# Selective scan: the product u x B made by GpSimd from broadcast rows of B, in place of TensorE's products with a diagonal of B

**Trace summary.** One profiled execution on the slowest core, in us unless ns is written; L12 is line 12 of the kernel. 1 busy time (PEld: TensorE's weight loads), 2 busy tenths in 40 slices (PEclk: granted clock), 3 DMA queues, 4 the chain that ended last, 5 costly groups with the idle time before them and its releaser, 6 DMA issues. The chain is left out here.

```text
span 8753.9 us, 109130 instructions
## 1 busy us (share of the span) xinstructions
PE 7379.0 (84%) x38548; PEld 3089.9 (35%) x38548; DVE 5697.6 (65%) x8970; ACT 4427.0 (51%) x5608; POOL 440.2 (5%) x889
## 2 busy tenths in 40 slices
PE   5666999898699989949979595979998799899799
PEld 4442222343422224426634242422223333343344
DVE  6765999443499954429965453669996677654755
ACT  7883777534367763343333333337774356533032
POOL 0000000000100000001100000010000111100000
PEclk7786999999899999959989797979999799999999
DMA  0001000110100001001212020230001200021633
GB/s 11 1 1 46 17 19 12 39 39 21 36 23 20 16 30 39 30 7 66 70 40 63 24 64 4 67 65 20 19 9 57 75 20 22 21 95 62 162 88 96
DMA packets 279051, 353.86 MB, mean 40 GB/s; under 512 B 116032, under 2 KB 150976, under 8 KB 277248
## 3 DMA queue, kind: packets, MB, share of 16 engines
q1 hardware_dynamic: 278544, 347.24, 13.5%
HBM read 313.52 MB, written 31.98 MB: 39 GB/s over the span
## 5 line engine op out<-in xcount | busy, mean ns | idle before, releaser
L1254 DVE TENSOR_REDUCE a_halves<-a_ring 128x1 f32<-128x512 f32 (+3 forms) x3840 | 2316.6, 656 | 290.7 <-PE a_ring L1090 189.1
L1238 ACT ACTIVATE a_prob<-a_s_ps 128x1024 f32<-128x1024 f32 (+3 forms) x1920 | 1801.5, 980 | 674.7 <-PE a_s_ps L1127 669.7
L1090 PE MATMUL a_ring<-a_ks,a_qs 51*128 51x512 bf16 (+3 forms) x3840 | 1239.5, 384 | 103.3 <-DVE a_halves L1254 57.4
L519 ACT ACTIVATE m_gated<-m_gate_ps,m_ba 128x512 f32<-128x512 f32 x896 | 615.1, 687 | 1189.7 <-PE m_gate_ps L452 1139.6
L472 PE MATMUL m_out_ps<-m_hid,m_wd 128*128 128x512 f32 x2048 | 1039.6, 596 | 0.0
L1143 PE MATMUL a_o_ps<-a_prob,v 128*9 128x512 f32 (+3 forms) x7680 | 973.2, 589 | 2.9 <-ACT a_prob L1238 1.4
L1127 PE MATMUL a_s_ps<-a_qs,a_ks 51*128 51x512 bf16 (+3 forms) x3840 | 811.5, 375 | 106.2 <-ACT a_prob L1238 77.4
L1090 PEld LDWEIGHTS a_ring<-a_ks,a_qs 51*128 51x128 bf16 x3840 | 297.8, 94 | 1089.0 <-DVE a_halves L1254 885.8
L660 DVE TENSOR_TENSOR m_hid<-m_gated,m_wide 128x512 f32<-128x512 f32 x512 | 354.6, 693 | 497.6 <-PE m_out_ps L472 488.0
L647 DVE SCALAR_TENSOR_TENSOR m_hid<-m_up_ps,m_bb,m_gated 128x512 f32<-128x512 f32 x384 | 288.2, 751 | 483.8 <-PE m_up_ps L457 403.6
L457 PE MATMUL m_up_ps<-xn,m_wb 128*128 128x512 f32 x1024 | 527.1, 596 | 24.6 <-DVE m_hid L647 24.6
(11 more groups left out here) (463 smaller groups left out, 9271.9 us busy)
## 6 DMA issues: line engine op xcount, KB each, us to landing
m_wide<-m_in_dram SPq DMA_DIRECT2D x768, 128.0 KB, 2.9
m_wide<-m_in_dram SPq DMA_DIRECT2D x256, 256.0 KB, 3.2
s_cn<-c_rows SPq DMA_DIRECT2D x64, 512.0 KB, 3.6
heads<-i_part SPq DMA_DIRECT2D x192, 128.0 KB, 1.7
a_qs<-heads SPq DMA_DIRECT2D x768, 32.0 KB
a_ks<-heads SPq DMA_DIRECT2D x768, 32.0 KB
l_vs<-l_v_rows SPq DMA_DIRECT2D x64, 256.0 KB
l_gs<-l_g_rows SPq DMA_DIRECT2D x64, 256.0 KB, 8.0
```

The costliest lines, as they stand in the source:

```text
L519: nc.scalar.activation(gated[0:part, u % (2 if glu else HELD), :], gate_ps[0:part, u % 2, :], ACT.Silu if glu else ACT.Relu, bias=bias).th ...
L1090: mm = nc.tensor.matmul(ring[:, (use + i) % 3, 0:keys], qs[rows, g, pair, q * 128:(q + 1) * 128], ks[rows, g, pair, kh * TB:kh * TB + keys ...
L1238: nc.scalar.activation(prob[:, step % 4, 2 * pair:2 * pair + 2, off:TB], s_ps[:, use % 2, :, off:TB], ACT.Exp, scale=SCALE).then_inc(s.s_r ...
L1254: V.reduce_max(halves[:, q // 4, j * 4 + q % 4, kh:kh + 1], ring[:, use % 3, 0:keys], AX.X).then_inc(s.ring_read, 1)
```

**Timings so far.**

| | us |
|---|---|
| median of 3 runs | 8757.01 (8748.76 to 8759.6) |
| the profiled execution's own time | 8755.64 |
| its span, first to last instruction | 8753.9 |

**Task.**

```python
def _selective_scan(x, delta, Bm, Cm, A):
    h0 = jnp.zeros((x.shape[0], A.shape[0], A.shape[1]), x.dtype)

    def step(h, inp):
        xt, dt, bt, ct = inp
        A_bar = jnp.exp(dt[..., None] * A)
        h = A_bar * h + (dt * xt)[..., None] * bt[:, None, :]
        y = jnp.einsum('ben,bn->be', h, ct)
        return (h, y)
...
A = -jnp.exp(A_log)
delta = jax.nn.softplus(x @ wd1.T @ wd2.T + wd2_b)
Bm = x @ wb.T
Cm = x @ wc.T
y = _selective_scan(x, delta, Bm, Cm, A)
```

**Modification.** GpSimd now multiplies u, where it lies in SBUF, by a row of B, once for each item, and writes the result `bu` to SBUF; the scan reads it there. B is made in the same form as C, stored to DRAM, and each of its rows is broadcast to 128 partitions by a DMA, as those of C are. The diagonals, the turned u, and TensorE's eight products for each item go away. `bu` and the rows of B and C have three buffers each.

```diff
-    N, NT, CHUNKS = 16, 2, SEQ // 128
+def selective_scan(nc, name, u, xc, delta, a_log, w_b, w_c, b_dram, c_dram):
+    N, NT = 16, 2
     PER, ITEMS = N * NT, BATCH * N * NT
-    TURN_AT = (10, 20)
-    Y_BANK, BU_BANK = 0, 4
+    HELD = 3
+    Y_BANK, C_BANK, B_BANK = 0, 4, 6
...
         ident = sb("ident", [128, 128])
-        wc = sb("wc", [128, NT, 32])
-        wb = sb("wb", [128, NT, N])
+        wbc = sb("wbc", [128, 2, NT, 32])
         a_col = sb("a_col", [128, NT, N])
-        b_tok = sb("b_tok", [128, BATCH * CHUNKS, N])
-        diag = sb("diag", [128, 2, CHUNKS, 128])
-        ut = sb("ut", [128, 2, NT, SEQ])
+        rows = sb("rows", [128, 2, SEQ])
         decay = sb("decay", [128, 2, SEQ])
+        bu = sb("bu", [128, HELD, SEQ])
         hs = sb("hs", [128, SEQ])
         hc = sb("hc", [128, 2, SEQ])
-        cn = sb("cn", [128, 2, SEQ])
-        s = semaphores(nc, name, "zeroed a_load loads consts a_step c_ps c_read c_saved b_ps b_read turned turned_read "
-                                 "diag_ready decay_ready bu_ready state hc_ready summed y_read cn_even cn_odd")
+        bn = sb("bn", [128, HELD, SEQ])
+        cn = sb("cn", [128, HELD, SEQ])
+        s = semaphores(nc, name, "zeroed a_load loads consts a_step b_ps c_ps b_read c_read b_saved c_saved decay_ready "
+                                 "bu_ready state hc_ready summed y_read bn0 bn1 bn2 cn0 cn1 cn2")
+        b_loaded, c_loaded = (s.bn0, s.bn1, s.bn2), (s.cn0, s.cn1, s.cn2)
...
         @block.sync
         def _(sp):
             sp.dma_start(a_col[:], a_log.rearrange("(t p) n -> p t n", p=128)).then_inc(s.a_load, 16)
+            sp.wait_ge(s.zeroed, 1)
             with nc.allow_non_contiguous_dma("16 values per row"):
-                sp.dma_start(wb[:], w_b.rearrange("(t p) n -> p t n", p=128)).then_inc(s.loads, 16)
-                sp.wait_ge(s.zeroed, 1)
-                sp.dma_start(wc[:, :, 0:N], w_c.rearrange("(t p) n -> p t n", p=128)).then_inc(s.loads, 16)
-            sp.wait_ge(s.c_read, 1)
-            for b in range(BATCH):
-                sp.dma_start(c_dram[b], hs[32 * b:32 * b + N, :]).then_inc(s.c_saved, 16)
-            sp.wait_ge(s.c_saved, 16 * BATCH)
+                for i, w in enumerate((w_b, w_c)):
+                    sp.dma_start(wbc[:, i, :, 0:N], w.rearrange("(t p) n -> p t n", p=128)).then_inc(s.loads, 16)
+            for i, (read, to, saved) in enumerate(((s.b_read, b_dram, s.b_saved), (s.c_read, c_dram, s.c_saved))):
+                sp.wait_ge(read, 1)
+                for b in range(BATCH):
+                    sp.dma_start(to[b], rows[32 * b:32 * b + N, i, :]).then_inc(saved, 16)
             for m in range(BATCH * N):
-                if m >= 2:
-                    sp.wait_ge(s.hc_ready, NT * (m - 1))
                 b, n = divmod(m, N)
-                sp.dma_start(cn[:, m % 2, :], c_dram[b, n:n + 1, :].to_broadcast([128, SEQ])).then_inc(
-                    s.cn_odd if m % 2 else s.cn_even, 16)
+                if m == 0:
+                    sp.wait_ge(s.b_saved, 16 * BATCH)
+                if m >= HELD:
+                    sp.wait_ge(s.bu_ready, NT * (m - HELD + 1))
+                sp.dma_start(bn[:, m % HELD, :], b_dram[b, n:n + 1, :].to_broadcast([128, SEQ])).then_inc(
+                    b_loaded[m % HELD], 16)
+                if m == 0:
+                    sp.wait_ge(s.c_saved, 16 * BATCH)
+                if m >= HELD:
+                    sp.wait_ge(s.hc_ready, NT * (m - HELD + 1))
+                sp.dma_start(cn[:, m % HELD, :], c_dram[b, n:n + 1, :].to_broadcast([128, SEQ])).then_inc(
+                    c_loaded[m % HELD], 16)
 
         @block.gpsimd
         def _(pool):
-            pool.memset(wc[:], 0.0).then_inc(s.zeroed, 1)
+            pool.memset(wbc[:], 0.0).then_inc(s.zeroed, 1)
             pool.memset(ident[:], 0.0).then_inc(s.consts, 1)
             pool.wait_ge(s.consts, 1)
             pool.affine_select(out=ident[:], in_=ident[:], compare_op=ALU.not_equal, fill=1.0, base=0,
                                pattern=[[-1, 128]], channel_multiplier=1).then_inc(s.consts, 1)
-            pool.wait_ge(s.b_read, 1)
-            for m in range(BATCH * N):
-                b, n = divmod(m, N)
-                if m >= 2:
-                    pool.wait_ge(s.bu_ready, NT * (m - 1))
-                pool.affine_select(out=diag[:, m % 2],
-                                   in_=b_tok[:, b * CHUNKS:(b + 1) * CHUNKS, n:n + 1].to_broadcast([128, CHUNKS, 128]),
-                                   compare_op=ALU.is_equal, fill=0.0, base=0, pattern=[[0, CHUNKS], [-1, 128]],
-                                   channel_multiplier=1).then_inc(s.diag_ready, 1)
+            for k in range(ITEMS):
+                b, n, t, tok = place(k)
+                m = k // NT
+                if t == 0:
+                    pool.wait_ge(b_loaded[m % HELD], 16 * (m // HELD + 1))
+                if k >= HELD:
+                    pool.wait_ge(s.state, k - HELD + 1)
+                nc.gpsimd.tensor_tensor(bu[:, k % HELD], u[t][:, tok], bn[:, m % HELD], ALU.mult).then_inc(s.bu_ready, 1)
 
         @block.tensor
         def _(pe):
             pe.wait_ge(s.loads, 32)
-            for h in range(2):
-                for k in range(NT):
-                    for b in range(BATCH):
-                        mm = nc.tensor.matmul(ps[32 * b:32 * b + 32, BU_BANK + h, :], wc[:, k, :],
-                                              xc[k][:, b * SEQ + h * TB:b * SEQ + (h + 1) * TB],
-                                              start=(k == 0), stop=(k == NT - 1), skip_group_check=True)
-            mm.then_inc(s.c_ps, 1)
-            for c in range(BATCH * CHUNKS):
-                for k in range(NT):
-                    mm = nc.tensor.matmul(ps[:, BU_BANK + 2, c * N:(c + 1) * N], xc[k][:, c * 128:(c + 1) * 128],
-                                          wb[:, k, :], start=(c == 0 and k == 0), stop=(k == NT - 1),
-                                          skip_group_check=True)
-            mm.then_inc(s.b_ps, 1)
+            for i, (bank, done) in enumerate(((B_BANK, s.b_ps), (C_BANK, s.c_ps))):
+                for h in range(2):
+                    for k in range(NT):
+                        for b in range(BATCH):
+                            mm = nc.tensor.matmul(ps[32 * b:32 * b + 32, bank + h, :], wbc[:, i, k, :],
+                                                  xc[k][:, b * SEQ + h * TB:b * SEQ + (h + 1) * TB],
+                                                  start=(k == 0), stop=(k == NT - 1), skip_group_check=True)
+                mm.then_inc(done, 1)
             pe.wait_ge(s.consts, 2)
-            def turn(b, t, bank):
-                for c in range(CHUNKS):
-                    mm = nc.tensor.transpose(ps[:, bank + c // 4, c % 4 * 128:(c % 4 + 1) * 128],
-                                             u[t][:, (b * CHUNKS + c) * 128:(b * CHUNKS + c + 1) * 128], ident[:])
-                mm.then_inc(s.turned, 1)
-            def spread(k):
-                b, n, t, _ = place(k)
-                j = turn_of(k)
-                if j is not None:
-                    pe.wait_ge(s.state, k - 1)
-                    turn(b + 1, j % NT, turn_bank(k))
-                    pe.wait_ge(s.state, k)
-                elif turn_of(k - 1) is not None and k:
-                    pe.wait_ge(s.turned_read, NT + turn_of(k - 1) + 1)
-                elif k >= 2:
-                    pe.wait_ge(s.state, k - 1)
-                if k % PER == 0:
-                    pe.wait_ge(s.turned_read, NT * (b + 1))
-                pe.wait_ge(s.diag_ready, k // NT + 1)
-                bank = bu_bank(k)
-                for c in range(CHUNKS):
-                    mm = nc.tensor.matmul(ps[:, bank + c // 4, c % 4 * 128:(c % 4 + 1) * 128],
-                                          ut[:, b % 2, t, c * 128:(c + 1) * 128], diag[:, k // NT % 2, c, :],
-                                          start=True, stop=True, skip_group_check=True)
-                mm.then_inc(s.bu_ready, 1)
-            for t in range(NT):
-                turn(0, t, Y_BANK + 2 * t)
-            pe.wait_ge(s.c_read, 1)
-            pe.wait_ge(s.b_read, 1)
-            spread(0)
-            spread(1)
             for k in range(ITEMS):
                 b, n, t, _ = place(k)
-                if k + 2 < ITEMS:
-                    spread(k + 2)
                 pe.wait_ge(s.hc_ready, k + 1)
-                if n == 0:
-                    if b == 0:
-                        pe.wait_ge(s.turned_read, NT)
-                    else:
-                        pe.wait_ge(s.y_read, NT * (b - 1) + t + 1)
+                if n == 0 and b:
+                    pe.wait_ge(s.y_read, NT * (b - 1) + t + 1)
                 for j in range(2):
                     mm = nc.tensor.matmul(ps[:, Y_BANK + 2 * t + j, :], ident[:], hc[:, k % 2, j * TB:(j + 1) * TB],
                                           start=(n == 0), stop=(n == N - 1), skip_group_check=True)
```

(41 more changed lines are left out.)

**Effect.** Slower: a run takes 2.5% more time than it did.

The kernel after takes 8976.31 us (median of 4 runs, 8961.88 to 8978.62) beside 8756.89 us of the kernel before, a ratio of 1.0247 (95% interval 1.0235 to 1.0259), or 219 us more. The profiled execution spans 8975.1 us, against 8753.9.

A forecast was written before the change was run, and what follows sets the result against it. The prediction took VectorE to bound the scan stage, with scan, product with C and GpSimd's product taking turns after the change. Loop and opening summed to 8757 + 238 - 23 = 8972; it predicted 8970 us, between 8915 and 9000.

The forecast's parts named there:

- VectorE bounds the loop, so taking products from TensorE buys little inside it: Scan stage: VectorE's scan and product with C are busy 454 of about 483 us; idle some 0.2 us an item.
- A GpSimd product and a VectorE instruction with two SBUF operands take turns, and the scan becomes such an instruction: Scan loop: the engines exclude each other while VectorE reads two SBUF tiles, as the scan does with `bu` in SBUF.
- Three turns of 2.29 + 1.22 + 2.12 = 5.63 us, the gaps made up by handovers: Each loop item: scan, product with C and GpSimd product in turn; loop 721 us instead of 483, 238 more.
- The opening is 23 us shorter: Before the first scan: B's small products and turning u go, about 10 us of B work comes; some 23 us earlier.
- The sum: Whole kernel: 8757 + 238 for the loop - 23 for the opening = 8972 us.
- The rival of the prediction: Scan loop: GpSimd's product fits into each scan; loop 471 us, kernel about 8722; chance of faster 0.09.

**Why the prediction was right.**

The forecast was 8970 us between 8915 and 9000, and slower with a chance of 0.88; measured were 8976.31. The main cause of the slowdown is that VectorE's scan, which now reads two SBUF tiles, and GpSimd's product take turns, so that an item takes 5.61 us in place of 3.68. The mechanism was forecast as it came; some of its prices were off and offset each other. The steps (an item is one scan and one product with C on VectorE, and in the kernel after one product u x B on GpSimd):

- *VectorE bounds the loop, so taking products from TensorE buys little inside it.* Right. With the decay moved to PSUM and TensorE's products gone the loop took 473.3 us, against 483.5 before: 10 us is all that the removal gives there.
- *A GpSimd product and a VectorE instruction with two SBUF operands take turns, and the scan becomes such an instruction.* Right, and this is the main cause of the measured outcome. The scan's record grew from 2.287 to 4.191 us in the mean, 244 us over 128 items, and the loop from 483.5 to 716.4 us, 233 more, as VectorE's idle time and its products with C shrank by 11. With only the decay moved to PSUM, and all GpSimd work kept, the scans took 2.291 us and the kernel 8735.03 us. Without GpSimd's products from the fourth item on the scans took 2.292 us (median) with both operands in SBUF. With two GpSimd memsets an item in their place, 1.90 us together, 2.292 us too.
- *Three turns of 2.29 + 1.22 + 2.12 = 5.63 us, the gaps made up by handovers.* The sum was right, two of its parts were not. Measured were 5.61 us from item to item. GpSimd's product takes 2.34 us while VectorE is idle, not 2.12: that price came from an instruction with one bf16 operand, and this one reads float32 twice (whether the type makes the difference was not tried). But two handovers an item each give back about 0.14 us: GpSimd ended 2.20 us after the product with C, and the scan 2.15 us after GpSimd. The turns are 1.22 + 2.20 + 2.15 and a gap of 0.04. That these two offset each other is luck. The loop was put at 721 us and took 716.4, mainly as the last two scans have no GpSimd work beside them, which saves about 4 us.
- *The opening is 23 us shorter.* The first scan started 22.05 us sooner. From the stage's first load to the first scan it took 42.82 us before and 21.64 after, 21.2 less; the other 0.9 us lie ahead of the stage, in code that is the same.
- *The sum.* Loop and opening make 232.9 - 22.1 = 210.8 us of the 221.2 by which the spans differ. The other 10.3 us lie behind the stage, in code that the change did not touch, and the prediction had no term for them. Five of them are in the scan of the gated attention: from its first scan instruction to its last it took 185.5 us before and 190.5 after, but 181.1 with the decay in PSUM, 175.3 without GpSimd's products and 181.8 with the memsets, and its code is the same in all five. VectorE's waits for loads do not explain the five, as they fell there from 35.8 to 25.2 us. The whole stretch behind the loop took 4324.8 us before, 4335.1 after, and 4322.1 with the decay in PSUM. The profiled execution with the decay in PSUM reached the stage 13.0 us later than that of the kernel before, through unchanged code too, and ten runs of that kernel lie between 8721.67 and 8751.33 us. So these 10 us can't be put down to the change; what sets them was not tried. They and the loop's shortfall of about 5 us against the forecast partly cancel in the total, so that its closeness, within 7 us, is in part luck.

The rival of the prediction, that the scan at half the product's pace would let GpSimd in between, with the loop at 471 us and the kernel at 8722, is refuted in both directions. In the loop the scan waits for GpSimd (4.22 us in place of 2.29). In the opening of the kernel without GpSimd's later products, the third product began inside the first scan and took 4.33 us in place of 2.34, ending 2.15 us after the scan.

The Trainium skill says the same, in "SBUF — State Buffer", section "Who interferes with whom": a VectorE instruction with two SBUF inputs contends with a GpSimd instruction that reads SBUF, not with one that only writes it. The traces agree: 4.22 us for a scan beside a product, 2.29 beside memsets. By the Trainium skill, "SBUF — State Buffer", section "SBUF: two separate sides", whichever starts first has the shared ports for its whole instruction, and the other is blocked. The traces agree here too: the product with C, 0.04 us ahead of GpSimd's, kept its 1.22 us, and begun behind GpSimd's it took 3.13 us.

Such a wait does not show as idle time. The profile of the kernel after gives VectorE's idle time before the scans as 39.3 us and names no GpSimd instruction but the first; the 244 us stand as busy time of scans that have become longer. The waits of GpSimd likewise name only the scan that frees its buffer (280.7 us), and its record of 3.33 us holds about 1.1 us of waiting. A mean length that differs from the one that the same shape has elsewhere is the sign to look for.

The product with C, and not GpSimd's, goes first after a scan by a margin of only 0.04 us in one item of the kernel after and 0.11 in the next. In the kernel after the order should matter little, as all three take turns anyway; that is argued. With the decay in PSUM it decides the gain: the one time that GpSimd had begun first, in the opening, the product with C took 3.13 us, and the item 5.59 in place of 3.68. That the same would hold item for item through the loop was not tried.

**What to carry to other kernels.**

Before work goes to GpSimd beside a busy VectorE, count the SBUF operands of VectorE's instructions: if two, and GpSimd reads SBUF too, add the lengths, here 5.6 us an item in place of 3.7. Take each length from an instruction with the same operand types, too: 2.34 us here with two float32 operands, 2.12 with one in bf16. Moving one operand of VectorE's long instruction to PSUM undoes it; here ScalarE's decay could go there (1.118 us an item, 1.148 to SBUF), and what was 2.5% slower became 0.3% faster than the kernel before. Then see that GpSimd's work fits beside the instructions that have one SBUF operand: here 2.20 us, beside a scan of 2.29.

**What the runs showed of the hardware beyond that.**

The granted clock of TensorE was lower in the loop of the kernel after than in that of the kernel with only the decay moved to PSUM (the windows; columns: window, length, busy time and count of each engine, granted clock, DMA share, GB/s). Kernel after:

```profile
3924.00:4640.00 716.00, 417.63 (x508) 129.11 (x508) 694.83 (x256) 150.15 (x132) 423.18 (x127) 0.64 0.28 92
```

The kernel with the decay in PSUM:

```profile
3938.00:4410.00 472.00, 256.19 (x508) 87.22 (x508) 450.85 (x256) 147.30 (x133) 422.70 (x127) 0.99 0.41 139
```

TensorE sums the result with the same two products an item in both. 5.61 us apart, they ran at a mean granted clock of 0.64, between the levels of 1.2 and 2.4 GHz, with a median of 1057 ns for each matmul recorded; 3.68 us apart they ran at 0.99 and 592 ns. In the kernel before, where TensorE was busy for 465 of the loop's 483 us, the clock was 0.99 too. The lower clock had no part in the time: TensorE waited for VectorE's product with C in both (307.8 us before its products in the kernel after, 226.2 with the decay in PSUM), and the profile shows no wait of VectorE for TensorE in either loop.
